# An attention and feed-forward layer: more scores in three float32r products, a reordered slot, and a first projection in halves

## What was changed

Batches 1 to 15 are split. In a slot the statistics of batch b+2 come ahead of the first quantisation pass, and the low parts of operands are made in two places. Fewer passes lie in the slots (43 in place of 52 by the end of attention) and more in the first block, some after its chunks. At the start three filler products go, the context of batch 1 is transposed ahead of the first scores, and the first group sum comes after the first attention product; the last attention product has a bank of its own. The first projection accumulates half of its 16 chunks for all four tiles, in four banks, and then the other half; the weights of the second half are cast by VectorE.

```diff
-WAKE = (7, 3)
+WAKE = 7
-    SPLIT = (3, 4, 5, 6, 7, 8)
+    SPLIT = tuple(range(1, B))
-    PASSES_OF_SLOT = (0, 0, 0, 3, 7, 10, 13, 16, 20, 25, 30, 34, 37, 41, 45, 50, 52)
-    PASSES_OF_CHUNK = (53, 55, 56, 58, 59, 61, 62, 64, 65, 67, 68, 70, 71, 72)
+    PASSES_OF_SLOT = (0, 0, 0, 4, 7, 11, 15, 17, 21, 24, 28, 29, 32, 33, 36, 41, 43)
+    PASSES_OF_CHUNK = (44, 46, 47, 49, 50, 52, 53, 54, 56, 57, 59, 60, 62, 63, 65, 66)
...
+        last_out = pair[1][:, 1, :]
+        out_banks = [pair[0][:, 0, :], pair[0][:, 1, :], acc[0][:, :], acc[1][:, :]]
...
             # VectorE, slot(b)
-                quantise(at, min(at + 1, end))
                 if ahead:
                     ln1_stats(b + 2)
-                if b + 1 in SPLIT:
-                    low_parts(b + 1)
-                if ln2_slot(b):
-                    ln2_stats(b - LN2_AT)
+                quantise(at, min(at + 1, end))
                 if ahead:
                     ln1_stats_made(b + 2)
                     ln1_aggregate(b + 2, p)
-                quantise(min(at + 1, end), min(at + 2, end))
+                if 2 <= b + 1 <= LAST:
+                    k_low(b + 1)
+                if ahead:
+                    ln1_variance(b + 2, p)
+                if ln2_slot(b):
+                    ln2_stats(b - LN2_AT)
+                if 2 <= b + 1 <= LAST:
+                    q_low(b + 1)
...
             # VectorE, after the chunks of the first block
-                    ln2(TPB, normed[0])
-                    ln2(TPB + 1, normed[0])
+                    at, end = PASSES_OF_CHUNK[-1], (Q_OPS + 1) * STEPS // 2
+                    for t in (TPB, TPB + 1):
+                        ln2_stats(t)
...
+                    quantise(at, end)
+                    for c in range(HC // 2, HC):
+                        wp_cast(c)
...
             # TensorE
+            def project_in_halves():
+                pe.wait_ge(h_ready, HC - 1 + FREE)
+                for half in range(2):
+                    for u in range(TPB):
+                        for c in range(half * HC // 2, (half + 1) * HC // 2):
+                            if u == 0:
+                                pe.wait_ge(wp_late if half else wp_ready, c % (HC // 2) + 1)
+                                pe.wait_ge(hl_ready, c + 1 + FREE)
+                            for part, rows in enumerate((h_hi, h_lo)):
+                                last = nc.tensor.matmul(out_banks[u], rows[:, c, u * P:(u + 1) * P], WpT[:, c, :],
+                                                        start=(c == 0 and part == 0),
+                                                        stop=(c == HC - 1 and part == 1))
...
-            wake(WAKE[0])
+            wake(WAKE)
             pe.wait_ge(ident_made, 2)
             transpose_ctx(0, 0, 16)
-            wake(WAKE[1])
+            transpose_ctx(1, 1, 16)
             qk(0, 0, 0)
```

More of the change, by code:

```diff
@@ L69, in xattn_ffn @@
     LN2_AT = B - TPB - 1
-    SPLIT = (3, 4, 5, 6, 7, 8)
[L71 to L77, removed]
-    PASSES_OF_SLOT = (0, 0, 0, 3, 7, 10, 13, 16, 20, 25, 30, 34, 37, 41, 45, 50, 52)
-    PASSES_OF_CHUNK = (53, 55, 56, 58, 59, 61, 62, 64, 65, 67, 68, 70, 71, 72)
+    SPLIT = tuple(range(1, B))
+    STEPS_OF_SLOT = {1: (0,), 2: (1, 2), 3: (3, 4), 4: (5,), 5: (6,), 6: (7,), 7: (8,), 8: (9,), 9: (10,), 10: (11,),
+                     11: (12,), 12: (13, 14), 13: (15,), 15: (16,)}
+    TURNS_AT = {2: (1, 2), 3: (3, 4), 4: (5,), 5: (6,), 6: (7,), 7: (8,), 8: (9,), 9: (10,), 10: (11,), 11: (12,),
+                12: (13, 14), 13: (15,), 14: (16,), 15: (17, 18), 16: (19,), 17: (20,), 18: (21,)}
+    STEP_OF_CHUNK = {0: 18, 2: 19, 4: 20, 6: 21, 8: 22, 10: 23}
+    MAGNITUDES_AT = {0: 19, 2: 20, 4: 21, 6: 22, 8: 23}
+    CASTS_AT = {12: (0, 1), 13: (2, 3), 14: (4, 5), 15: (6, 7)}
+    PASSES_OF_SLOT = (0, 0, 0, 4, 7, 11, 15, 17, 21, 24, 28, 29, 32, 33, 36, 41, 43)
+    PASSES_OF_CHUNK = (44, 46, 47, 49, 50, 52, 53, 54, 56, 57, 59, 60, 62, 63, 65, 66)
     assert S == P and D == 512 and H == 4 * D and GU_STEPS == B
@@ L97, in xattn_ffn @@
         x2_parts = sb("x2_parts", [P, 2, D], F16)
+        x2_parts_odd = sb("x2_parts_odd", [P, 2, D], F16)
         w_in = [sb(f"w_in{i}", [P, W_COLS], BF16) for i in range(4)]
@@ L196, in xattn_ffn @@
         GU_PAIRS = GU_STEPS // 2
-        ATTENTION_STEPS = 20
+        ATTENTION_STEPS = 17
         Q_OPS = 5
@@ L229, in last_pair, with turned_ctx, parts_of @@
             return n // 2 - 3
+        def turned_ctx(b):
+            return attn_out[:, :] if b == 1 else vt_bank[:, :]
+        def parts_of(t):
+            if isinstance(t, int) and t < TPB:
+                return x2_parts_early[t % 2], x2_turned_early[t % 2]
+            if isinstance(t, int) and t < 2 * TPB and t % 2:
+                return x2_parts_odd, x2_turned_odd
+            return x2_parts, x2_turned
         block = stack.enter_context(nc.Block())
@@ L278, in _ @@
             for b in (LAST + 1, LAST + 2):
-                for n in STEPS_OF_SLOT[b - 2]:
+                for n in STEPS_OF_SLOT.get(b - 2, ()):
                     if n < GU_STEPS:
@@ L328, in rstd2_of, with x2_low @@
                 nc.gpsimd.tensor_tensor(rstd2[:, :], var_eps2[:, :], neg_half[:, 0:1], ALU.pow).then_inc(rstd2_ready, 1)
-            def x2_low(t, rows, parts):
+            def x2_low(t, rows):
+                parts, _ = parts_of(t)
                 pool.wait_ge(x2h_ready, t + 1)
@@ L349, in slot @@
                     t = b - 1 - LN2_AT
-                    x2_low(t, x2_early[t % 2], x2_parts_early[t % 2])
+                    x2_low(t, x2_early[t % 2])
                 if b + 2 <= LAST:
@@ L384, in chunks @@
                         if cc == 1 and not last:
-                            x2_low((b + 1) * TPB + j, normed[0], x2_parts)
+                            x2_low((b + 1) * TPB + j, normed[0])
                 if first:
@@ L399, in ffn_block @@
                     rstd2_of(TPB)
-                    x2_low(TPB, normed[0], x2_parts)
+                    x2_low(TPB, normed[0])
                     rstd2_of(TPB + 1)
@@ L412, in ffn_block @@
                             rstd2_of(t)
-                        x2_low(t, normed[0], x2_parts)
+                        x2_low(t, normed[0])
             ffn_block(0)
@@ L458, in wp_out, with x2_high @@
                                      ACT.Copy, scale=row_up[:, c:c + 1]).then_inc(wp_ready, 1)
-            def x2_high(t, rows, parts):
+            def x2_high(t, rows):
+                parts, turned_parts = parts_of(t)
                 act.wait_ge(x2_ready, t + 1)
[L462 to L465, removed]
+                if not isinstance(t, int) or t >= 2 * TPB:
+                    act.wait_ge(x2_turned, t * 16 - 16 * (TPB + 2))
+                elif t >= TPB:
+                    wait(act, turned_parts, (t - TPB) // 2 * 16)
+                else:
+                    wait(act, turned_parts, t // 2 * 16)
                 nc.scalar.activation(parts[:, 0, :], rows[:, :], ACT.Copy).then_inc(x2h_ready, 1)
@@ L470, in _ @@
             vt_out(0, 0)
+            vt_out(1, 1)
             def slot(b):
                 steps = STEPS_OF_SLOT.get(b, ())
[L474 to L477, removed]
+                if b >= 2:
                     vt_out(b, b % 2)
@@ L484, in slot @@
                                          scale=float(S) ** -0.5).then_inc(sig_ready, 1)
[L485 to L490, removed]
+                    if i == 0 and ln2_slot(b - 1):
+                        t = b - 1 - LN2_AT
+                        x2_high(t, x2_early[t % 2])
+                if b == 1:
+                    magnitudes(0)
+                    magnitudes(1)
+                    scale_out(0)
+                    magnitudes(2)
+                elif b > 1:
+                    if steps:
+                        scale_out(steps[0])
+                    for n in STEPS_OF_SLOT.get(b + 1, ()):
+                        magnitudes(n)
+                    if len(steps) == 2:
+                        scale_out(steps[1])
             for b in range(B):
@@ L495, in _ @@
             magnitudes(ATTENTION_STEPS + 1)
+            scale_out(ATTENTION_STEPS)
             def ffn_block(b):
@@ L516, in chunks @@
                             scale_out(STEP_OF_CHUNK[c - 1])
+                        if first and c in CASTS_AT:
+                            for i in CASTS_AT[c]:
+                                wp_out(i)
                         act.wait_ge(h_ready, g + 1 + FREE)
@@ L524, in chunks @@
                             magnitudes(MAGNITUDES_AT[c])
-                        if first and c in CASTS_AT:
-                            for i in CASTS_AT[c]:
-                                wp_out(i)
                         if cc == 1 and not first and not last:
-                            x2_high((b + 1) * TPB + j, normed[0], x2_parts)
+                            x2_high((b + 1) * TPB + j, normed[0])
                 if first:
@@ L533, in ffn_block @@
                         chunks(j)
```

(113 more changed lines are left out.)

12 lines of the change are left out of this document (6 added, 6 removed).

## The computation

```python
# x, ctx: (16, 128, 512) float32; w_gate_up: (4096, 512); w_proj: (512, 2048)
q = layernorm(x)                                            # rows of 512
s = sigmoid(einsum('bdn,bdm->bnm', q, ctx) / sqrt(128))     # (16, 512, 512)
x = x + einsum('bvn,bnm->bvm', ctx, s)
n = layernorm(x)
gate, up = split(n @ ternary_quant(w_gate_up).T)            # groups of 64 weights: q * mean(|w|), q in -1, 0, 1
h = rms_norm(silu(gate) * up)
x = x + h @ ternary_quant(w_proj).T
```

## Where the time went without the edit

| | |
|---|---|
| median of 3 runs | 472.93 us |
| profiled execution | 471.65 us, span 469.8 us |
| busy: PE, DVE, ACT, POOL | 463.4 (99%), 316.6 (67%), 198.7 (42%), 154.4 us (33%) |
| chain that ended last | PE 96%, DMA 3% |
| granted TensorE clock | 9 (full) in all 40 slices |
| 98 to 118 us (late slots) | DVE busy 18.1 of 20 us, ACT 13.7 |
| 130 to 190 us (chunks of the first block) | DVE busy 46.9 of 60 us, ACT 40.7 |
| waits of PE seen up to 145 us | 1.5 us at the start, 1.2 us, 0.4 us |

### Profiler output for the unedited kernel

The page is one execution under the profiler, slowest core; times in us unless marked ns, Lnnn a source line. Parts: engine busy times, 40 slices in busy tenths (PEclk is TensorE's granted clock), DMA queues, the critical chain, the costliest instruction groups (busy, mean ns, idle before and its releaser), DMA issues.

```text
span 469.8 us, 6431 instructions
## 1 busy us (share of the span) xinstructions
PE 463.4 (99%) x1970; PEld 219.4 (47%) x1970; DVE 316.6 (67%) x438; ACT 198.7 (42%) x288; POOL 154.4 (33%) x150
## 2 busy tenths in 40 slices
PE   8899999999999999999999999999999999999997
PEld 4356654444444444444444454444445444444443
DVE  5359999798787876434899841398995028888511
ACT  3788866757657686511343300134331003333100
POOL 4113331446202223531465530055644004334200
PEclk9999999999999999999999999999999999999999
DMA  8988898799903443142111011111011110000011
GB/s 212 222 195 160 159 209 125 140 128 184 161 25 75 78 71 67 24 90 68 22 22 22 0 30 38 45 22 22 0 22 22 45 45 2 0 0 0 0 46 45
DMA packets 56914, 33.40 MB, mean 71 GB/s; under 512 B 43936, under 2 KB 48032, under 8 KB 56896
## 3 DMA queue, kind: packets, MB, share of 16 engines
q1 hardware_dynamic: 49504, 23.21, 22.7%
q0 software_dynamic: 7392, 9.96, 13.9%
HBM read 20.97 MB, written 4.19 MB: 54 GB/s over the span
## 4 chain that ended last, share of the span: by engine, by line
PE 96%; DMA 3%; DVE 0%; ACT 0%; issue 0%; POOL 0%; POOLq 0%
PE pair L903 47%; PE acc L924 24%; PE acc L847 12%; PE pair L830 6%; PE w_bank L838 2%; DMA w_in<-w_gate_up 2%; PE acc L814 1%; PE pair L826 1%; PE pair L828 1%; PE pair L827 1%; DMA WT<-w_in 1%; PE w_bank L936 1%; ACT w_abs L442 0%; DVE X L797 0%; DVE X L583 0%
## 5 line engine op out<-in xcount | busy, mean ns | idle before, releaser
L903 PE MATMUL pair<-x2T,WT 128*128 128x512 f16 (+1 forms) x1024 | 222.3, 379 | 0.0
L903 PEld LDWEIGHTS pair<-x2T,WT 128*128 (+1 forms) x1024 | 100.2, 98 | 121.1 <-issue 0.6
L381 POOL TENSOR_TENSOR sq_acc<-sq_acc,silu 128x512 f32<-128x512 f32 x48 | 62.1, 1293 | 136.8 <-ACT silu L522 136.8
L779 DVE SCALAR_TENSOR_TENSOR h_lo<-h,row_down,h_hi 128x512 f32 (+1 forms) x64 | 98.6, 1541 | 6.6 <-ACT h_hi L520 1.6
L924 PE MATMUL acc<-WpT,h_lo 128*128 128x512 bf16 x256 | 97.0, 379 | 0.0
L924 PE MATMUL acc<-WpT,h_hi 128*128 128x512 bf16 x256 | 97.0, 379 | 0.0
L522 ACT ACTIVATE silu<-h 128x512 f32<-128x512 f32 x64 | 40.1, 626 | 91.9 <-DVE h L764 91.9
L512 ACT ACTIVATE silu<-pair 128x512 f32<-128x512 f32 x64 | 37.6, 588 | 74.1 <-PE pair L903 73.4
L764 DVE TENSOR_TENSOR h<-silu,pair 128x512 f32<-128x512 f32 x64 | 43.7, 683 | 22.2 <-ACT silu L512 9.3
L847 PE MATMUL acc<-scores,VT 128*128 128x512 f32 x128 | 57.6, 593 | 0.4 <-DVE X L583 0.4
L797 DVE SCALAR_TENSOR_TENSOR X<-acc,inv_rms,X 128x512 f32<-128x512 f32 (+1 forms) x16 | 12.0, 751 | 65.3 <-PE acc L924 60.3
(11 more groups left out here) (76 smaller groups left out, 373.5 us busy)
## 6 DMA issues: line engine op xcount, KB each, us to landing
X<-x SPq DMA_DIRECT2D x16, 256.0 KB, 3.8
C<-ctx SPq DMA_DIRECT2D x16, 256.0 KB, 3.4
w_in<-w_gate_up POOLq DMA_DIRECT2D x16, 256.0 KB, 5.0
out<-X SPq DMA_DIRECT2D x16, 256.0 KB, 2.0
w_in<-w_proj POOLq DMA_DIRECT2D x8, 256.0 KB, 6.4
sq_acc<-silu POOLq DMA_DIRECT2D x7, 256.0 KB, 3.3
normed<-silu POOLq DMA_DIRECT2D x7, 256.0 KB, 3.2
WT<-w_in SPq DMA_TRANSPOSE x16, 4.9
```

The source lines that it names most:

```text
L381: nc.gpsimd.tensor_tensor(sq_acc[:, :], sq_acc[:, :], silu[cc % 2][:, :], ALU.add).then_inc(acc_ready, 1)
L779: nc.vector.scalar_tensor_tensor(row(h_lo, c), h[p][:, :], column(row_down, c), row(h_hi, c), ALU.mult, ALU.subtract).then_inc(hl_ready, 1)
L903: last = nc.tensor.matmul(pair[p][:, side, :], w[:, k * P:(k + 1) * P], rows, start=(k == 0 and part == 0), stop=(k == KD - 1 and part == 1))
```

## A guess before measuring

The prediction took TensorE, busy in 99% of the span, to bound the kernel: 472.9 - 6.0 (split batches) - 1.5 (start and bank waits, fillers) + 1.0 (new waits) = 466.4 us, range 463.8 to 469.8.

## Measured

Run time went up by 0.99%.

The changed kernel takes 477.92 us (median of 4 runs, 475.49 to 479.93) against 472.59 us for the kernel before, with a fourth run now: slower by 1.0%, at a ratio of 1.0099 (95% interval 1.0067 to 1.0131). Its profiled execution took 477.34 us.

A forecast was written before the change was run, and what follows sets the result against it.

The forecast's parts named there:

- A split batch saves 0.67 us: From first transposition to end of scores: 3.20 us split, 3.87 us unsplit; nine more split batches take out 6.0 us.
- VectorE would just hold in the slots: Added passes on nine batches, some 12 us, are about matched by nine quantisation passes leaving slots with VectorE busy 18.1 of 20 us.
- The rival that late slots become bound by VectorE or ScalarE: Seven late slots 1.3 us longer each, more waits at the projection's second half, about 477 us; slower had chance 0.06.
- the slower first scores: At the start: a slower clock in the first scores without the filler products, a smaller loss; no size given.
- The path ends with TensorE, so what leaves its order leaves the time: TensorE, busy 99% of the span, bounds the kernel; the change is worth what leaves its order, unless helpers hold it up.
- 1 us of new waits: Allowance for waits that the change adds, 1.0 us put back into the forecast sum; no place given.
- the forecast's own sum: Whole kernel: 472.9 - 6.0 - 1.5 + 1.0 = 466.4 us.
- The start gains 1.5 us: 1.5 us counted of 2.9 us from group sum, last product's bank and fillers, since the start waits for batch 1's split operands.
- The wait of 1.21 us for magnitudes: The group sum's 1.21 us wait for its magnitudes was to go by moving it behind an attention product.
- The three filler products: At the start, three filler products of about 1.3 us leave TensorE's order.
- Passes and casts after the chunks fit into the first half of the projection: First block, where VectorE had 13 of 60 us free: passes and casts left after the chunks fit there.

## Afterwards

### Why the prediction was wrong

It forecast 466.4 us and a faster kernel; 477.9 us were measured, 5.3 us slower than before.

**The main cause: the first feed-forward chunk waits for its fourth tile, and pays for the wait twice.** Attention ended 3.8 us sooner (126.1 in place of 129.97 us), but the chunk also needs four transposed tiles, and the last of them, issued by SyncE at 121.5 us behind a transposition of weights, landed 8.3 us later, at 129.8 us. Before, it was issued at 121.2 us in the same order and landed 5.9 us later, at 127.1 us: attention moved forward and its tile did not. TensorE stood 3.75 us, which ate the whole gain, and then ran the first sixteen products mostly at clock 0.50 (1.2 GHz): 6.17 in place of 3.62 us. With those two transpositions exchanged and nothing else, the kernel took 472.5 us in place of 477.9: the tile landed at 127.8, the chunk began at 127.88, and the sixteen products took 3.61 us. With the tiles prepared a slot earlier it took 472.6 us. The size is less certain than the cause: in a kernel that left most of the last two blocks of the projection's weights unquantised, the same exchange saved 2.8 us (473.3 to 470.5), not 5.4. And the exchange only brings the time back to that of the kernel before; what kept the forecast gain away beyond it are a wait of 1.3 us that stayed ahead of the chunk, the start and the projection.

Point by point:

- *A split batch saves 0.67 us.* Right. Slots 9 to 14 took 42.4 us (72.59 to 115.03) in place of 47.3 (70.41 to 117.69); 0.9 us of that are two group sums fewer, and the rest is 0.66 us a slot.
- *VectorE would just hold in the slots.* Right: from slot 3 to the end of attention TensorE's records show no wait. The rival that late slots become bound by VectorE or ScalarE, with about 477 us, hit the number with a mechanism that did not occur there; that the number nearly agrees is luck. Its waits in the projection, and the slower first scores that the forecast named as a smaller loss, did come.
- *The path ends with TensorE, so what leaves its order leaves the time; 1 us of new waits.* This step failed. TensorE's recorded waits grew from 3.1 to 11.3 us, 3.75 us of them ahead of the first chunk, and the slow clock behind that wait came on top. The chain showed TensorE for 96% of the span, but a chain says nothing of how much later the next input may come. The fourth tile had 2.9 us to spare, and attention was to end 7.5 us sooner by the forecast's own sum. That tile's path (normalise, two parts, a place in SyncE's queue, a landing of 5.9 us) was not followed at all. Nor was it looked at that putting quantisation off puts the weights' transpositions off too: from 108 to 130 us six of the projection's were issued in place of five, though the DMA queues moved no more in all (3.39 MB in place of 3.77), so a larger volume is not the reason.
- *The start gains 1.5 us.* Failed, with the sign: slot 3 began 2.2 us later (29.71, not 27.54 us). The second batch's context landed only at 7.9 us, so TensorE stood 2.42 us, and the first scores took 5.29 in place of 3.79 us, with the granted clock at 0.50 from 10 to 12 us. The wait of 1.21 us for magnitudes, which was to go, came back as waits of 0.53 and 1.15 us of the first two group sums. With seven fillers in that gap, on top of the exchanged transpositions, the time fell from 472.5 to 469.3 us and slot 3 began at 26.8 us. The three filler products had been counted as 1.3 us of waste; filler products in that gap kept the first scores at full speed (3.60 us).
- *Passes and casts after the chunks fit into the first half of the projection.* Missed by 2.0 us: TensorE waited 1.18 us for the first cast of the second half and 0.83 us ahead of the second block. With the last six passes cut to two columns both waits went, and on top of the exchanged transpositions that gave 470.5 in place of 472.5 us.

The stages add up. First chunk: 0.1 us sooner than before. To the projection: 3.4 us more (2.55 of clock, 0.87 of two group sums that moved there). Projection: 2.3 us more (2.0 of waits). That is 5.6 of the 5.7 us between the spans. Taken from the exchanged kernel's 472.5 us, the fillers' 3.2 us and the passes' 2.0 us would leave 467.3 us, near the forecast; the two were not run together, and other gains here did not simply add, so this is an estimate and not a measurement.

The Trainium skill, "TensorE: Matmul & The Clock Gate", Part 1, says of the gate that "the default state is throttled, and activity releases the throttle"; the traces here agree, with 0.50 granted after 3.75 us of idle time and 1.00 kept after 1.34 us. The Trainium skill, "DMA: Bandwidth & Descriptors", section "Queues, rings and completion order", says that each DMA engine consumes a ring's descriptors in order; the exchange agrees with it, as the tile landed 2.0 us sooner (127.8 in place of 129.8 us).

What stays open: what made the landing 8.3 us long. The exchange brought it to 6.9 us, the kernel before had 5.9, and transpositions of the same size in the later blocks had a median of 3.0 us; no run took single loads or transpositions of weights away.

### What to carry to other kernels

Before shortening a stage on the engine that bounds a kernel, follow the last input of the next stage back through its engines and its queue, and read how much earlier that stage could have begun: that slack, here 2.9 us, caps the gain unless the input itself comes sooner. Work that is put off takes its transfers with it, and they may stand in front of something urgent in the same queue; order a queue by need. And idle time of TensorE is to be priced with the half clock that may follow it: filler products that look like waste may be what keeps the next stage at speed.

### What the runs showed that was not expected

TensorE's clock did not react to every gap in front of the first chunk: after 1.34 us (the two transpositions exchanged) it stayed at 1.00 and the sixteen products took 3.61 us; after 2.85 us (with the start of the kernel before) they took 5.30 us, after 3.75 us (the changed kernel) 6.17 us, and after 4.01 us (the last six passes cut) 5.08 us. So the price of a gap of 3 to 4 us varied by more than 1 us between runs. Nor was a gap that long needed: with the tiles prepared a slot earlier, TensorE stood 2.11 us ahead of the first group sum, and the granted clock was 0.53 from 26 to 28 us. The clock column did not show every slow stretch either: with the exchange alone the first scores took 6.09 us, not 3.60, while it read 1.00. The time of a known group of products is the safer sign.

VectorE was slower where GpSimd worked at the same time. In the changed kernel (timelines of VectorE and GpSimd), at the end of the first block's chunks and the start of its projection:

```profile
185.37 0.75 DVE L822 SCALAR_TENSOR_TENSOR h_lo<-h,row_down,h_hi 128x512 f16<-128x512 f32 x1
...
190.09 1.76 DVE L822 SCALAR_TENSOR_TENSOR h_lo<-h,row_down,h_hi 128x512 f16<-128x512 f32 x1
...
189.33 1.97 POOL L410 TENSOR_TENSOR sq_acc<-sq_acc,normed 128x512 f32<-128x512 f32 x1 [2.58 <-DMA normed<-silu]
```

The same VectorE pass took 0.75 us while GpSimd made no sum and 1.76 us beside GpSimd's sum, which itself took 1.97 in place of 1.26 us in the kernel before. This lengthened VectorE's work around the projection, where the casts came 1.2 us late; how much of that wait it made was not tried.
